# Token products: an add of halves on GpSimd, eight-wide sums on VectorE, rows loaded from GpSimd, a first stack in two parts

### What does this kernel compute?

```python
xn = layernorm(x)
x = x + attn(xn) + ffn(xn)

# attn: per token, each of 16 heads looks at the heads up to itself
q, k, v = (xn @ W.T).reshape(b, l, 16, 16)            # for Wq, Wk, Wv
A = softmax(causal(einsum('blhd,blgd->blhg', q, k)))  # 16 x 16 for every token
out = einsum('blhg,blgd->blhd', A, v)

# ffn: causal attention over the 2048 tokens (rotary, 16 heads of 16), then
h = rms(x, w_ln2); logits = h @ w_router              # top 2 of 8 experts
y = silu(h @ gate_e) * (h @ up_e) @ down_e            # and one shared expert
```

### What does the change do?

GpSimd, after the four products of a tile, adds the upper eight of the sixteen products of each pair of heads to the lower eight; VectorE then sums eight. The rows of a tile are loaded by GpSimd's own queue, at the end of the tile two before, instead of by SyncE at a step of the attention. ScalarE's `hi` copy of a weight stage moves from 6 to 9 steps after the tile's start. The first stack is loaded as two parts of 512 columns, three transfers for each of the projection tiles 8 to 15, instead of 1024 columns at tiles 10 to 15; TensorE waits for each part. In the third stage the rows' normalisation stands ahead of the shared expert's Silu in ScalarE's program.

```diff
-HI_AT = {split_step(n, 6): n for n in range(NIC)}
+HI_AT = {split_step(n, 9 if n < NIC - 1 else 6): n for n in range(NIC)}
...
+STACK_AT = 8
...
-                if at == step and (w in BANKED or (w, c) == ("weights", NCH - 1)) == banked:
+                if at == step and (w in BANKED or w == "normalise" or (w, c) == ("weights", NCH - 1)) == banked:
...
-                if t == FIRST_TILES + 2:
-                    for par in range(2):
-                        sp.wait_ge(sq_out[par], 32 * FIRST_TILES // 2)
-                    sp.wait_ge(k_ones, 1)
-                    sp.wait_ge(q_zero[0], 1)
-                if FIRST_TILES + 2 <= t < FIRST_TILES + 8:
-                    for n in range(2):
-                        stack_part(0, 2 * (t - FIRST_TILES - 2) + n, slice(0, FIRST_COLS), stk_first)
+                unit, part = divmod(t - STACK_AT, 4)
+                if unit in (0, 1):
+                    if part == 0:
+                        for par in range(2):
+                            sp.wait_ge(sq_out[par], 32 * 2 * (unit + 1))
+                        if unit == 0:
+                            sp.wait_ge(k_ones, 1)
+                            sp.wait_ge(q_zero[0], 1)
+                        else:
+                            sp.wait_ge(stk_first, 16 * STACK_PARTS)
+                    for n in range(3):
+                        stack_part(0, 3 * part + n, slice(unit * CH, (unit + 1) * CH), stk_first)
...
-            load_a(0)
-            load_a(1)
-            next_a = 2
...
-                if next_a < NT and s == token_step(next_a - 1):
-                    load_a(next_a)
-                    next_a += 1
...
-                    last = pool.tensor_tensor(qkp[b][:, :, :, :], q.unsqueeze(2).broadcast_to([P, 4, n, HD]),
-                                              k.unsqueeze(1).broadcast_to([P, 4, n, HD]), ALU.mult)
+                    pool.tensor_tensor(qkp[b][:, :, :, :], q.unsqueeze(2).broadcast_to([P, 4, n, HD]),
+                                       k.unsqueeze(1).broadcast_to([P, 4, n, HD]), ALU.mult).then_inc(a_pair, 1)
+                for b in range(4):
+                    pool.wait_ge(a_pair, t * 4 + b + 1)
+                    low, high = qkp[b][:, :, :, 0:HD // 2], qkp[b][:, :, :, HD // 2:HD]
+                    last = pool.tensor_tensor(low, low, high, ALU.add)
                 last.then_inc(a_prod, 1)
...
+                if not last_tile and at_least(NT - 3, t if isinstance(t, int) else 0):
+                    pool.wait_ge(a_done, t + 1)
+                    pool.dma_start(ain[:, par, :], sa[bass.ds(t + 2, 1), :, :].rearrange("a p d -> p (a d)")).then_inc(a_in[par], 16)
                 lo_of_stage(t, par)
...
+            for t in range(2):
+                pool.dma_start(ain[:, t, :], sa[t]).then_inc(a_in[t], 16)
             products(0, 0, 0)
...
-                    ins = dve.tensor_reduce(alog[:, 4 * kind:4 * kind + 4, 0:4 * (kind + 1)], qkp[kind][:, :, :, :], AX.X, ALU.add)
+                    ins = dve.tensor_reduce(alog[:, 4 * kind:4 * kind + 4, 0:4 * (kind + 1)], qkp[kind][:, :, :, 0:HD // 2], AX.X, ALU.add)
...
-                if i == PIECE_END[FIRST_COLS // CH - 1]:
-                    pe.wait_ge(stk_first, 2 * 16 * 12)
+                if i in PIECE_END[0:FIRST_COLS // CH]:
+                    pe.wait_ge(stk_first, (PIECE_END.index(i) + 2) * 16 * 12)
```

More of the change, by code:

```diff
@@ L501, in block_program @@
         a_prod = sem("a_prod")
+        a_pair = sem("a_pair")
         a_log = sem("a_log")
@@ L735, in _ @@
                 sp.wait_ge(sq_out[par], 32 * (FIRST_TILES + 4) // 2)
-            sp.wait_ge(stk_first, 16 * STACK_PARTS)
+            sp.wait_ge(stk_first, 2 * 16 * STACK_PARTS)
             load_stack(0, slice(FIRST_COLS, FIRST_COLS + CH), stk_first)
@@ L762, in _ @@
                 sp.wait_ge(sa_out[par], 2 * 16 * (NT // 2))
[L764 to L767, removed]
             sp.wait_ge(sx_out, 16 * NCH)
```

### Where does the old version spend its time?

One profiled execution on the slowest core, in us unless ns is written; L12 is line 12 of the kernel. 1 busy time (PEld: TensorE's weight loads), 2 busy tenths in 40 slices (PEclk: granted clock), 3 DMA queues, 4 the chain that ended last, 5 costly groups with the idle time before them and its releaser, 6 DMA issues.

```text
span 919.6 us, 15752 instructions
## 1 busy us (share of the span) xinstructions
PE 823.7 (90%) x4909; PEld 540.5 (59%) x4909; DVE 650.0 (71%) x1378; ACT 472.2 (51%) x781; POOL 544.7 (59%) x625
## 2 busy tenths in 40 slices
PE   4896999999898699998979979899989999899996
PEld 3675765545454345454535535445568888788885
DVE  6765997888988497888867947946535566456645
ACT  3442226655556446565545646566754343466641
POOL 7995432678877585788686786755140533234434
PEclk9998999999999799999988988999999999999999
DMA  6468579336338842446962201131379911333318
GB/s 223 161 193 241 185 133 156 104 96 193 82 84 182 169 116 83 122 132 116 208 140 76 69 35 41 70 114 55 125 240 234 241 49 49 86 112 98 105 42 268
DMA packets 98604, 120.25 MB, mean 131 GB/s; under 512 B 15607, under 2 KB 79162, under 8 KB 97338
## 3 DMA queue, kind: packets, MB, share of 16 engines
q1 hardware_dynamic: 77438, 92.88, 38.0%
q10 hardware_dynamic: 17680, 17.97, 8.1%
q0 software_dynamic: 3408, 8.43, 2.6%
HBM read 57.66 MB, written 61.71 MB: 130 GB/s over the span
## 4 chain that ended last, share of the span: by engine, by line
PE 38%; issue 25%; POOL 22%; DVE 5%; DMA 4%; ACT 3%; SPq 2%; POOLq 0%; DVEq 0%; ACTq 0%
POOL qkp L985 6%; PE mx L1838 4%; PE o L1952 4%; PE st L1933 4%; POOL avp L1022 3%; POOL avp L1004 2%; DMA ain<-sa 2%; PE pg L2041 2%; POOL mraw L1043 2%; PE pu L2030 1%; DVE mxp L1453 1%; POOL rt L932 1%; PE pg L2042 1%; PE pg L2043 1%; POOL rt L937 1%
## 5 line engine op out<-in xcount | busy, mean ns | idle before, releaser
L1247 ACT ACTIVATE pt<-st 128x1024 f32<-128x1024 f32 (+3 forms) x320 | 274.6, 894 | 161.5 <-PE st L1933 91.3
L1453 DVE TENSOR_REDUCE mxp<-mx 128x1 f32<-128x512 f32 (+1 forms) x468 | 288.5, 662 | 93.2 <-PE mx L1838 73.7
L1838 PE MATMUL mx<-ks,qs 128*128 128x512 f32 (+3 forms) x640 | 229.7, 413 | 17.3 <-DMA ks<-sq 7.3
L1933 PE MATMUL st<-qs,ks 128*128 128x512 f32 (+3 forms) x640 | 197.2, 393 | 31.2 <-ACT pt L1247 26.3
L1838 PEld LDWEIGHTS mx<-ks,qs 128*128 128x128 f32 x640 | 115.0, 193 | 148.3 <-DVE mxp L1453 83.1
L1952 PE MATMUL o<-pt,v 128*17 128x512 f32 (+3 forms) x1280 | 153.7, 553 | 0.0
L1933 PEld LDWEIGHTS st<-qs,ks 128*128 128x128 f32 x640 | 114.4, 197 | 66.1 <-ACT pt L1247 46.2
L1004 POOL TENSOR_TENSOR avp<-aexp,ain 128x256 f32<-128x256 f32 (+1 forms) x64 | 79.9, 1281 | 74.6 <-ACT aexp L1280 74.6
L985 POOL TENSOR_TENSOR qkp<-ain 128x256 f32<-128x256 f32 (+1 forms) x64 | 97.3, 1554 | 27.3 <-DMA ain<-sa 27.3
L1022 POOL TENSOR_TENSOR avp<-avp 128x128 f32<-128x128 f32 (+2 forms) x144 | 92.8, 674 | 0.0
L1110 POOL DMA_INDIRECT yrows<-xin,rows x39 | 38.3, 981 | 70.2 <-ACT xin L1332 70.2
(11 more groups left out here) (252 smaller groups left out, 1612.5 us busy)
## 6 DMA issues: line engine op xcount, KB each, us to landing
hrows<-pad ACTq DMA_DIRECT2D x17, 1032.0 KB, 7.7
mraw<-wmoe SPq DMA_DIRECT2D x17, 384.0 KB, 4.1
wsp<-mhi SPq DMA_DIRECT2D x17, 384.0 KB, 5.3
wsp<-mraw SPq DMA_DIRECT2D x17, 384.0 KB, 7.0
ain<-sa SPq DMA_DIRECT2D x16, 384.0 KB, 3.3
rows<-hrows SPq DMA_DIRECT2D x39, 129.0 KB
qs<-sq SPq DMA_DIRECT2D x18, 256.0 KB
ks<-sq SPq DMA_DIRECT2D x18, 256.0 KB
```

The source lines that it names most:

```text
L1247: act.activation(pt[:, s % 2, pr, :, off:CH], st[pr][:, :, off:CH], ACT.Exp).then_inc(exped, 1)
L1453: dve.tensor_reduce(mxp[:, u % 2, r, pairs[0]:pairs[-1] + 1, e, k0 // CH], bank[:, 0:w * len(pairs)].rearrange("p (s k) -> p s k", k=w), A ...
L1838: last = pe.matmul(bank[:, n * w:(n + 1) * w], qs[g % 2][:, pair, e, q0:q0 + P], ks[g % 2][:, pair, k0:k0 + w], start=n == 0, stop=not dia ...
L1933: last = pe.matmul(st[pr][:, e, off:CH], ks[g % 2][:, pr, kb * P:(kb + 1) * P], qs[g % 2][:, pr, e, c * CH + off:(c + 1) * CH], start=True ...
```

### What were the times without the change?

| what | value |
|---|---|
| median of three runs | 914.24 us (913.32 to 915.19) |
| the profiled execution: its own time | 921.41 us |
| its span in the profile | 919.6 us |
| mean granted TensorE clock | 0.959 |
| PE busy | 823.7 us (90%) |
| DVE (VectorE) busy | 650.0 us (71%) |
| POOL (GpSimd) busy | 544.7 us (59%) |
| ACT (ScalarE) busy | 472.2 us (51%) |
| chain that ended last | PE 38%, issue 25%, POOL 22%, DVE 5%, DMA 4%, ACT 3% |

### What was expected?

The prediction took GpSimd's round as the limit in eight of sixteen woven tiles, TensorE's steps elsewhere. Terms: +10 us GpSimd, -6 us VectorE's sums, -7 us first stack, together -3 us: 911 us, range 898 to 927 us.

### What happened to the run time?

The kernel now needs 2.0% more time.

The changed kernel takes 932.02 us (median of four runs, 926.03 to 934.98), the kernel before 914.72 us. The ratio is 1.0204 with a 95% interval of 1.0166 to 1.0242: slower by some 17 us. The profiled execution of the changed kernel took 934.45 us, with a span of 932.8 us. That of the kernel before had been 7 us above its own median, so the two traces lie 13.2 us apart and not 17. The time of a run goes with its mean granted TensorE clock: the changed kernel took 926.03 us at 0.968 and 934.98 at 0.956, and the kernel before, in later runs, 911.59 at 0.967 and 920.04 at 0.957. At like clocks the loss is therefore nearer 15 us.

A forecast was written before the change was run, and what follows sets the result against it.

The forecast's parts named there:

- the load is issued a whole tile ahead and is no longer waited for: GpSimd's round of one tile: the wait for the tile's rows goes, taking 3.06 us away.
- GpSimd's tight round: Woven stretch, 402.9 to 429.9 us: GpSimd is the limit; its round goes from 27.0 to about 28.8 us, 1.8 us more.
- The adds: GpSimd's round of one tile: four adds of halves cost 3.4 us, taken from the tree's first level at 3.33 us.
- Waiting for its own last result: GpSimd's round of one tile: a wait before the load's issue, about 0.4 us.
- issuing the load: GpSimd's round of one tile: the issue costs about 1.0 us, by GpSimd's other issues of 981 ns.
- products elsewhere start 28 to 34 us apart: Woven stretch: elsewhere the steps leave room, so GpSimd paces eight of sixteen tiles at some 1.2 us each, +10 us.
- The gain from VectorE's sums: Tiles not paced by GpSimd: four sums of 798 ns halve, 1.6 us less a tile; perhaps half shortens steps, -6 us.
- The normalisation was counted as nothing: Third stage: moving the rows' normalisation ahead of the shared expert's Silu changes the time by nothing.
- the 7 forecast: Projection stage: the first stack's earlier half removes TensorE's one wait of 7.3 us for `ks`, -7 us.
- the projection stage is serial on TensorE: Projection stage: being serial on TensorE, it passes the removed `ks` wait on to the end, -7 us.
- The weight copy: ScalarE's `hi` copy of a weight stage: moving it later changes the time by nothing.
- The way by which the prediction saw the time end slower: GpSimd paces twelve tiles by the full 1.8 us, VectorE's saving brings nothing: 929 us; chance of slower 0.36.

### Why was the prediction wrong?

The main cause of the 17 us is that the loads of the token rows moved from SyncE's queue to GpSimd's: with all of them on SyncE again, and the rest of the change in place, the kernel takes 909.1 us instead of 932.0, 23 us less (17 us between runs at the same granted clock of 0.968). Measured at the ends of the attention's 16 units, the changed kernel falls behind that run by 8.4 us in the second unit, where the first tile starts, by 9.9 us in the seventh, where one tile's rows land late, and by 4 us from the eighth to the eleventh, where another tile's do. The moved normalisation adds to it: with that alone put back the changed kernel takes 925.1 us, 7 us less. The remaining parts give some of it back: with both undone the kernel takes 905.0 us beside 911.4 for the kernel before.

**The step that failed: the load is issued a whole tile ahead and is no longer waited for.** The prediction took 3.06 us off GpSimd's tight round for this. The diff says otherwise. The load of tile t+2 goes into the buffer that tile t has just left, and the products of tile t+2 stand right behind the mask of tile t+1, so between issue and use lie only one subtraction and the mask: 3.4 us in the timeline, about as long as the shortest landing (3.2 us). GpSimd waits 28.1 us for rows in the changed kernel and 27.3 in the kernel before: nothing was taken away. And two landings grew, from 3.4 to 11.3 us for the seventh tile and from 5.5 to 7.3 for the eleventh (that of the twelfth shrank, from 9.5 to 6.1). The one of 11.3 us was issued 10 us behind the first of six stack loads of SyncE; with the loads on SyncE, the rows went ahead of these stack loads and landed in 4.6 us. SyncE's wait for the buffer had also kept its other transfers back, and this order went with it: with only the first two row loads on SyncE, the stack loads started 9.2 us earlier than with all sixteen there, and the seventh tile's rows, issued behind them by GpSimd, took 10.5 us. The order counts more than the queue as such: in the run with all row loads on SyncE, a load of weights of the same size, issued by SyncE just ahead of the stack loads, took 10.5 us too.

The Trainium skill, on its page "DMA: Bandwidth & Descriptors" (section "Queues, rings and completion order"), says that each DMA engine goes round the queues that have work for it, a packet at a time. The trace agrees so far as it shows it: on a queue of their own the rows still took 11.3 us beside the stack loads, and 3.2 at best.

**The adds were priced well, and the tight round was misread.** The prediction took 3.4 us a tile for the adds, and the trace has 3.3. It forecast a tight round of 28.8 us, and the changed kernel has 28.0. Waiting for its own last result, put at 0.4 us without a row for it, measured 0.67 us, and issuing the load 0.58 us instead of 1.0. But the prediction took the round of 27.0 us before as GpSimd's own limit. With the adds and the shorter sums put into the kernel before, and nothing else, the time stays where it was (ratio 0.9996, 0.9967 to 1.0025), and tight rounds still take 27.0 to 27.3 us: GpSimd's waits for the exponentials fell by 50 us in all, and the adds, 53 us, filled them. It also said that products elsewhere start 28 to 34 us apart; the same trace has rounds of 26.8, 26.9 and 27.6 us as well.

Taking the adds out of the changed kernel gave 12 us all the same (920.15 instead of 932.02). There GpSimd is behind after the late rows: its tight rounds take 28.0 us with the adds and 24.7 to 24.9 without, so only without them it makes up time. The load's issue and its wait lengthen these rounds by 1.0 us (28.0 beside 27.0 with the loads on SyncE), but from the eleventh tile to the sixteenth the changed kernel needs 143 us with its loads on GpSimd or on SyncE, so this 1.0 us is not where the time went.

**The gain from VectorE's sums, put at 6 us, did not show.** The sums save 1.3 us a tile, near the 1.6 forecast, but adds and shorter sums together left the time of the kernel before unchanged. No run had the one without the other, so their shares stay open.

**The term that was left out: the start of the first tile.** The prediction looked at rounds only. At the first tile the rows were issued on GpSimd at the same time as seven stack loads on SyncE and took 8.9 us; products started at 151.90 us instead of 145.71, the adds came on top, and VectorE stood 8.68 us at its first sum, with TensorE behind it. With the first two loads alone back on SyncE the kernel takes 923.8 us, 8 us less by the medians and 3 to 8 between runs at like clocks; in its trace the second unit ends 8.6 us earlier.

**The normalisation was counted as nothing and is 4 to 7 us.** In front of the Silu it waits for GpSimd's `rms` (3.15 us the first time), and ScalarE's in-order program makes the Silu wait too. Putting it back gave 7 us in the changed kernel (932.0 to 925.1), and 4 us where the loads were on SyncE (909.1 to 905.0).

**The first stack gave 1 to 3 us of the 7 forecast.** The wait for `ks` is gone, and TensorE's first maxima start at 79.02 us instead of 84.85. But the end of the attention's first unit comes only 1.2 us earlier in these two traces, and 2.7 us on the mean over all traces (148.3 us in the six with the new stack, 151.0 in the two with the old). The next limit stood close behind: ScalarE, and VectorE after it, wait for the buffer of the last tiles' queries to be written out, as ScalarE's timeline of the changed kernel shows,

```profile
83.86 0.60 ACT L1154 ACTIVATE sth<-qt 128x512 fp32r<-128x512 f32 x1 [3.33 <-DMA sq<-stl]
87.07 0.60 ACT L1154 ACTIVATE sth<-qt 128x512 fp32r<-128x512 f32 x1 [2.61 <-DMA sq<-stl]
```

and TensorE waits for VectorE's maxima up to 90 us in three pieces of 0.99, 1.88 and 1.54 us. So "the projection stage is serial on TensorE" was not true of its end.

**The weight copy was counted as nothing too.** In the kernel before ScalarE waits in three places between 200 and 640 us for the weights of this copy:

```profile
ACT mhi L1232 <- DMA mraw<-wmoe: 18.1, 3, 7.8
```

With only the adds and the shorter sums put into the kernel before it waits 16.5 us, and in every trace with the copy three steps later it waits none. The longest in the kernel before, 7.78 us, for weights that took 11.2 us to land beside the same six stack loads, holds up the exponentials behind it, and TensorE waits 6.72 us for these. In that run with the adds TensorE is busy for 2.53 of the 9 us from 308 to 317, and for 7.39 of the same 9 in the changed kernel with the row loads on SyncE, where the copy comes later; the seventh unit of the attention lasts 47.6 us in the one and 43.5 in the other. The runs with the loads on SyncE end below the kernel before, and this is the likeliest reason beside the first stack, but neither was run alone, so their shares stay open.

The way by which the prediction saw the time end slower (GpSimd paces twelve tiles by 1.8 us, 929 us) came near the measured 932 us by luck: the large parts were the first tile, the late landings and the normalisation, and none of them was in it.

### What carries over to other kernels?

Moving a load to another engine's queue moves two things: the issue, which costs that engine's time, and the order against the other transfers, which no semaphore states. Here the order was the larger part. An in-order issuer that waits for a buffer also holds back everything behind it, so ask what it will send earlier once that wait is gone, and whom that delays. How far ahead a load is issued is counted from where its buffer comes free to where it is read, in the instructions between, not in loop iterations.

A tight round that still holds waits is no proof that its engine is the limit; work put into the round (here 3.3 us a tile, at no cost) tells slack from limit. And an engine with slack in one kernel can be the limit in another: once a late load had put GpSimd behind, the same adds cost time.

### What did the runs show of the hardware?

- A direct load issued by GpSimd occupied it for 0.58 us and was preceded by 0.67 us of waiting for its own last result; the indirect ones took 0.97 and 1.02 us on the mean in the same trace.
- Loads of 384 KB landed 3.2 us after the issue at the shortest on GpSimd's queue, and 11.3 us at the longest that products waited for, where the DMA engines had been busy throughout for 10 us. In the run with all row loads on SyncE's queue, the rows took 2.8 us at the shortest, and weights of the same size beside the stack loads 10.5.
- By the Trainium skill, page "DMA: Bandwidth & Descriptors", section "Anatomy of one DMA — SWDGE (gpsimd) path", the estimate for 384 KB is 2.0 us and 0.9 us for the bytes, 2.9 us. The trace is close to that for the shortest landing, and the 11.3 us is far from it.
- Halving what VectorE sums took the mean sum from 798 to 465 ns, 42% less and not half.
